# A transformer block with adaptive norms: the output bias is added to the modulated norm instead of as constant rows in y

**Profile.** How to read it: one execution, slowest core, us unless ns; L and a number is a source line. 1 busy time by engine, 2 the same in 40 slices (tenths; PEclk the granted TensorE clock), 3 DMA queues, 4 the chain that set the end, 5 groups by cost and what they waited for, 6 DMA issues and landing times.

```text
span 90.3 us, 1405 instructions
## 1 busy us (share of the span) xinstructions
PE 82.7 (92%) x461; PEld 69.9 (77%) x461; DVE 72.4 (80%) x185; ACT 50.1 (55%) x97; POOL 21.2 (24%) x37
## 2 busy tenths in 40 slices
PE   3989719999999999999999999999999999999950
PEld 3749318898888887877778799988887788999950
DVE  4057699945999999999958397985999999998670
ACT  2200826659999997959904143288977667700000
POOL 3012794430456415300031200346300000000000
PEclk9999555899999999999999999999999999999999
DMA  1699999999600000000000000000000000003341
GB/s 40 134 356 395 380 389 386 404 411 363 200 9 0 0 0 4 0 0 0 7 0 0 0 0 0 0 0 0 0 7 0 0 4 0 0 0 116 123 174 59
DMA packets 5307, 8.95 MB, mean 99 GB/s; under 512 B 818, under 2 KB 2738, under 8 KB 5300
## 3 DMA queue, kind: packets, MB, share of 16 engines
q1 hardware_dynamic: 4720, 8.78, 27.1%
q10 hardware_dynamic: 580, 0.07, 0.5%
HBM read 7.81 MB, written 1.05 MB: 98 GB/s over the span
## 4 chain that ended last, share of the span: by engine, by line
PE 51%; DVE 29%; DMA 7%; issue 4%; ACT 2%; POOL 2%; SPq 1%; DVEq 0%
PE bank L944 23%; PE bank L911 8%; DMA x<-x_in 7%; PE bank L986 6%; PE bank L993 5%; PE bank L907 5%; DVE hm_lo L437 5%; DVE xn L426 3%; DVE stats L411 2%; PE bank L759 2%; PE bank L900 2%; DVE ks L512 2%; DVE hm_hi L433 2%; DVE kc L509 2%; POOL rstd L686 2%
## 5 line engine op out<-in xcount | busy, mean ns | idle before, releaser
L944 PE MATMUL bank<-hm_hi,w12q 128*128 128x512 f32 (+1 forms) x52 | 14.8, 365 | 0.0
L944 PE MATMUL bank<-hm_lo,w12q 128*128 128x512 f32 (+1 forms) x52 | 14.4, 358 | 0.0
L686 POOL TENSOR_TENSOR rstd<-var_eps,minus_half 128x2 f32<-128x2 f32 x8 | 5.6, 697 | 28.5 <-DVE neg_mean L418 28.5
L281 ACT ACTIVATE hm<-bank,mod,scale 128x256 f32<-128x256 f32 x16 | 8.2, 563 | 7.4 <-PE bank L759 4.3
L986 PE MATMUL bank<-w3q,hid_hi 128*128 128x256 f32 x48 | 10.7, 283 | 0.0
L944 PEld LDWEIGHTS bank<-hm_lo,w12q 128*128 128x128 f32 x52 | 9.2, 187 | 1.6
L944 PEld LDWEIGHTS bank<-hm_hi,w12q 128*128 128x128 f32 x52 | 9.0, 188 | 1.4
L386 ACT ACTIVATE sig<-bank 128x512 f32<-128x512 f32 (+1 forms) x12 | 7.1, 594 | 5.1 <-PE bank L944 5.0
L993 PE MATMUL bank<-w3q,hid_lo 128*128 128x256 f32 x40 | 9.9, 283 | 0.0
L986 PEld LDWEIGHTS bank<-w3q,hid_hi 128*128 128x128 f32 x48 | 8.7, 192 | 0.0
L379 ACT ACTIVATE hid_hi<-hid 128x512 fp32r<-128x512 f32 (+1 forms) x12 | 7.6, 633 | 2.0 <-DVE hid L642 1.9
(11 more groups left out here) (107 smaller groups left out, 173.8 us busy)
## 6 DMA issues: line engine op xcount, KB each, us to landing
w<-w_t SPq DMA_DIRECT2D x2, 704.0 KB, 10.6
wm<-wmod SPq DMA_DIRECT2D x1, 768.0 KB, 12.2
out<-x SPq DMA_DIRECT2D x3, 256.0 KB, 2.1
w<-w_t SPq DMA_DIRECT2D x1, 640.0 KB, 12.3
x<-x_in SPq DMA_DIRECT2D x2, 256.0 KB, 5.4
wm<-wmod SPq DMA_DIRECT2D x1, 512.0 KB, 5.6
w_in<-w_in_t SPq DMA_DIRECT2D x1, 512.0 KB, 7.3
x<-x_in SPq DMA_DIRECT2D x1, 512.0 KB, 8.2
```

The costliest lines, as they stand in the source:

```text
L281: nc.scalar.activation(hm[:, k, pair_cols(i)], turn_bank[layer][i][:, k * 2 * P:(k + 1) * 2 * P], ACT.Identity, bias=mod[:, shift_c, k:k + ...
L686: nc.gpsimd.tensor_tensor(rstd[:, layer, pair], var_eps[:, layer, pair], minus_half[:, :], ALU.pow).then_inc(rstd_ready, 1)
L944: last = nc.tensor.matmul(up_bank[n % 3][m][:, cs], w12q[:, k, c0[m]:c0[m] + P], t[:, k, h * N + cs.start:h * N + cs.stop], start=(i == 0 ...
```

**Timings so far.**

| | value |
|---|---|
| time, median of 3 runs | 92.36 us (92.16 to 92.69) |
| the profiled execution | 92.23 us, span 90.3 us |
| mean granted TensorE clock | 0.962 |
| PE busy | 82.7 us (92%) |
| DVE busy | 72.4 us (80%) |
| ACT busy | 50.1 us (55%) |
| POOL busy | 21.2 us (24%) |
| chain that ended last | PE 51%, DVE 29%, DMA 7% |

**Computes.**

```python
h = _layernorm(x) * (1 + ca) + sa
# attention: QKV = h W_in^T + b_in; rotary Q, K; A = sum over tokens of K/|K| * V
Y = einsum(A * Q, W_out) + b_out
x = x + ga * (Y + h)
h = _layernorm(x) * (1 + cb) + sb
# ffn, weights quantised to -1, 0, 1 by their mean size
x = x + gb * (((sigmoid(h w1^T) * (h w2^T)) w3^T))
```

**Patch.** The two selector rows, g2_r and what computes them go, and so does the matmul that put them into y. ScalarE adds b_out in place to hm, one chunk of 1024 columns at a time, after hm_lo is complete; the diagonal product then carries ga * (h + b_out). The products of q with wa now stand ahead of the diagonal ones. The sign pass over w2 moves behind q_pass(1), and the second quantising pass of w2 ahead of the third threshold. Row numbers of rows_src and rows shrink from four to two.

```diff
-            nc.vector.memset(two_rows[:, :].bitcast(F32), 0.0).then_inc(selector_zeroed, 1)
-            for r in (0, 32):
-                nc.vector.memset(two_rows[r:r + 1, :].bitcast(F32), 1.0).then_inc(selector_set, 1)
...
-                if t == 3:
-                    spread_rows(1, bank[6][:, D:2 * D], 1)
-                    nc.scalar.activation(g2_r[:, :], bank[6][0:33, D:2 * D], ACT.Identity).then_inc(g2_hi_ready, 1)
...
             q_cross(0)
-            signs(1)
+            def add_bias(k):
+                nc.scalar.activation(hm[:, k, :], hm[:, k, :], ACT.Identity, bias=bo[:, k:k + 1]).then_inc(hb_ready, 1)
+
+            act.wait_ge(hm_lo_ready, PAIRS)
+            add_bias(0)
             q_pass(0)
             q_cross(1)
+            add_bias(1)
             q_pass(1)
-            spread_rows(3, misc[:, GB_ROW:GB_ROW + D], 3)
+            signs(1)
+            spread_rows(2, misc[:, GB_ROW:GB_ROW + D], 1)
...
-            gate(0, GA, 2)
-            dve.wait_ge(gate_ready, 1)
-            nc.vector.tensor_tensor(rows_src[:, 1, :], rows_src[:, 2, :], bo[:, :], ALU.mult
-                                    ).then_inc(rows_src_ready, 1)
+            gate(0, GA, 0)
...
-            dve.wait_ge(g2_hi_ready, 1)
-            dve.wait_ge(rows_ready, 1)
-            nc.vector.tensor_tensor(g2_r[32:33, :], rows[32:33, 1, :], g2_r[32:33, :].bitcast(F32), ALU.subtract
-                                    ).then_inc(g2_lo_ready, 1)
...
             norm_stats(1, 1)
+            quantise(1, 1, 2)
             threshold(2)
-            quantise(1, 1, 2)
             norm_apply(1, 1)
...
-            pe.wait_ge(rows_src_ready, 1)
-            spread(bank[6][:, D:2 * D], 1).then_inc(rows_spread, 1)
             kv_tiles(3)
...
-                if 0 in tiles:
-                    nc.tensor.matmul(y_bank[i][:, :], two_rows[:, :], g2_r[:, :].unsqueeze(1).to_broadcast([33, 2, D]),
-                                     start=True, stop=False)
-                    pe.wait_ge(gate_at_ready, KC)
+                pe.wait_ge(gate_at_ready, KC)
+                pe.wait_ge(hb_ready, KC)
                 for e in tiles:
+                    t = 2 * i + e
                     for k in range(KC):
-                        t = 2 * i + e
+                        nc.tensor.matmul(y_bank[i][:, e * D:(e + 1) * D], q[:, k, t * P:(t + 1) * P],
+                                         wa[:, k, :], start=(e == 0 and k == 0), stop=False)
+                    for k in range(KC):
                         at = e * D + k * P
-                        nc.tensor.matmul(y_bank[i][:, at:at + P], hm[:, k, t * P:(t + 1) * P], gate_at[:, k, :],
-                                         start=False, stop=False)
-                    for k in range(KC):
-                        t = 2 * i + e
-                        last = nc.tensor.matmul(y_bank[i][:, e * D:(e + 1) * D], q[:, k, t * P:(t + 1) * P],
-                                                wa[:, k, :], start=False, stop=(e == 1 and k == KC - 1))
+                        last = nc.tensor.matmul(y_bank[i][:, at:at + P], hm[:, k, t * P:(t + 1) * P],
+                                                gate_at[:, k, :], start=False, stop=(e == 1 and k == KC - 1))
```

More of the change, by code:

```diff
@@ L77, in adaln_block @@
         minus_half = sb("minus_half", [P, 2])
-        two_rows = sb("two_rows", [33, P], F32R)
         sig_c = sb("sig_c", [P, KC])
@@ L88, in adaln_block @@
         gate_size = sb("gate_size", [P, 2, KC])
-        rows_src = sb("rows_src", [P, 4, KC])
-        shift = sb("shift", [P, KC])
-        rows = sb("rows", [P, 4, D])
+        rows_src = sb("rows_src", [P, 2, KC])
+        rows = sb("rows", [P, 2, D])
         gate_at = sb("gate_at", [P, KC, P])
@@ L136, in adaln_block @@
         kv_sum = early_sb("kv_sum", [P, 2, D])
-        g2_r = early_sb("g2_r", [33, D], F32R)
         a = early_sb("a", [P, KC])
@@ L170, in adaln_block @@
         out_stored = sem("out_stored")
-        g2_hi_ready, g2_lo_ready, selector_zeroed, selector_set = (
-            sem("g2_hi_ready"), sem("g2_lo_ready"), sem("selector_zeroed"), sem("selector_set"))
+        hb_ready = sem("hb_ready")
         brow_zeroed, exponent_set, ones_set = sem("brow_zeroed"), sem("exponent_set"), sem("ones_set")
@@ L177, in adaln_block @@
             sem("mod_summed"), sem("mod_a_ready"), sem("mod_ga_ready"), sem("mod_b_ready"))
-        gate_parts, gate_sized, gate_ready, shift_ready, rows_src_ready = (
-            sem("gate_parts"), sem("gate_sized"), sem("gate_ready"), sem("shift_ready"), sem("rows_src_ready"))
+        gate_parts, gate_sized, gate_ready = sem("gate_parts"), sem("gate_sized"), sem("gate_ready")
         rows_spread, rows_ready = sem("rows_spread"), sem("rows_ready")
@@ L341, in _ @@
                 if t == 4:
-                    spread_rows(2, bank[3][:, 0:D], 2)
+                    spread_rows(1, bank[3][:, 0:D], 0)
                 if t == 5:
@@ L400, in _ @@
             nc.vector.memset(brow[:, :], 0.0).then_inc(brow_zeroed, 1)
-            nc.vector.memset(two_rows[:, :].bitcast(F32), 0.0).then_inc(selector_zeroed, 1)
-            dve.wait_ge(selector_zeroed, 1)
-            for r in (0, 32):
-                nc.vector.memset(two_rows[r:r + 1, :].bitcast(F32), 1.0).then_inc(selector_set, 1)
             def norm_stats(layer, i):
@@ L481, in _ @@
             nc.vector.tensor_copy(mod[:, GA, :], misc_cols(GA, SB)).then_inc(mod_ga_ready, 1)
-            dve.wait_ge(bcol_loaded, 32)
-            dve.wait_ge(mod_a_ready, 2)
             dve.wait_ge(mod_ga_ready, 1)
-            gate(0, GA, 2)
-            dve.wait_ge(gate_ready, 1)
-            nc.vector.tensor_tensor(rows_src[:, 1, :], rows_src[:, 2, :], bo[:, :], ALU.mult
-                                    ).then_inc(rows_src_ready, 1)
+            gate(0, GA, 0)
             def quantise(i, k0, k1):
@@ L542, in _ @@
             dve.wait_ge(ident_loaded, 16)
+            dve.wait_ge(gate_ready, 1)
             for k in range(KC):
-                nc.vector.tensor_scalar(gate_at[:, k, :], ident[:, :], rows_src[:, 2, k:k + 1], None, ALU.mult
+                nc.vector.tensor_scalar(gate_at[:, k, :], ident[:, :], rows_src[:, 0, k:k + 1], None, ALU.mult
                                         ).then_inc(gate_at_ready, 1)
@@ L591, in _ @@
             dve.wait_ge(mod_b_ready, 3)
-            gate(1, GB, 3)
+            gate(1, GB, 1)
             q_sum(0)
@@ L599, in _ @@
             dve.wait_ge(w_out_loaded, 16)
-            dve.wait_ge(rows_ready, 2)
+            dve.wait_ge(rows_ready, 1)
             for k in range(KC):
-                nc.vector.scalar_tensor_tensor(wa[:, k, :], w_out[:, k, :], a[:, k:k + 1], rows[:, 2, :],
+                nc.vector.scalar_tensor_tensor(wa[:, k, :], w_out[:, k, :], a[:, k:k + 1], rows[:, 0, :],
                                                ALU.mult, ALU.mult).then_inc(wa_ready, 1)
@@ L664, in _ @@
             hid_lo_part(len(ORDER) - 1)
-            dve.wait_ge(rows_ready, 3)
+            dve.wait_ge(rows_ready, 2)
             for t in range(TILES):
                 dve.wait_ge(down_done, t + 1)
-                nc.vector.tensor_tensor(x[:, t, :], down_bank[t][:, 0:D], rows[:, 3, :], ALU.mult
+                nc.vector.tensor_tensor(x[:, t, :], down_bank[t][:, 0:D], rows[:, 1, :], ALU.mult
                                         ).then_inc(ffn_scaled, 1)
@@ L812, in a_columns @@
             def a_columns():
-                pe.wait_ge(g2_hi_ready, 1)
                 pe.wait_ge(kv_rot_ready, PAIRS)
@@ L852, in _ @@
             pe.wait_ge(hm_ready, KC * PAIRS)
-            spread(bank[3][:, 0:D], 2).then_inc(rows_spread, 1)
+            pe.wait_ge(gate_ready, 1)
+            spread(bank[3][:, 0:D], 0).then_inc(rows_spread, 1)
             kv_tiles(5)
@@ L880, in _ @@
             gamma(1)
-            pe.wait_ge(rows_ready, 2)
+            pe.wait_ge(rows_ready, 1)
             q_part(0, 1, q_pass_done)
@@ L888, in _ @@
             pe.wait_ge(thr_ready, 2)
-            spread(misc[:, GB_ROW:GB_ROW + D], 3).then_inc(rows_spread, 1)
+            spread(misc[:, GB_ROW:GB_ROW + D], 1).then_inc(rows_spread, 1)
             def y_pair(i, *tiles):
@@ L916, in _ @@
             pe.wait_ge(wa_ready, KC)
-            pe.wait_ge(selector_set, 2)
-            pe.wait_ge(g2_lo_ready, 1)
             for i in range(3):
                 y_pair(i, 0, 1)
-            pe.wait_ge(rows_ready, 3)
+            pe.wait_ge(rows_ready, 2)
             gamma(2)
```

**Predicted.** TensorE's matmuls were taken to bound the kernel during y, with VectorE's wa setting its start. Savings of 1.7 + 0.4 us, with 0.1 for the change-over, made 2.2 off 92.36: 90.2 us, range 89.6 to 91.2.

**After the run.** New time over old: 0.971, so faster.

| | before | after | ratio, 95% interval |
|---|---|---|---|
| first comparison, median | 92.37 us (92.16 to 92.69) | 90.54 us (89.42 to 91.48) | 0.971 (0.964 to 0.977) |
| second comparison, median | 92.45 us (92.21 to 93.51) | 89.83 us (89.46 to 90.26) | 0.971 (0.964 to 0.978) |

The ratio of the first comparison leaves out two runs of the changed kernel, 91.48 and 91.14 us, whose granted TensorE clock was 0.942 and 0.943; that is why its median lies above what the ratio gives. A ratio of 0.971 on 92.4 us is 2.7 us, with 2.1 to 3.3 by the interval. The same comes out at equal clock: the four runs of before at 0.981 took 92.21 to 92.43 us, the four runs of after at 0.976 to 0.981 took 89.42 to 89.94.

The account below looks back on a forecast made before the run.

Parts of the forecast that it names:

- The row products: While y is formed: four constant-row matmuls hold the TensorE chain for 0.43 us each, together 1.7 us, all saved.
- the change-over: In y, behind the row products: a shorter change-over on TensorE was to give 0.1 us in all.
- The start of y: Ahead of y: without VectorE's 0.41 us subtraction wa is ready about 0.4 us earlier, provided TensorE's spreading in front follows.
- the spread of the bias row: On TensorE ahead of y: it goes too, but off the path, so no saving was counted.
- The bias passes: ScalarE ahead of y: two passes, an estimated 1.0 us each, end near 40.5 or 40.2, just meeting y at 40.4.
- The way to a slower kernel: Ahead of y: bias passes stretch to 2.4 us each, y starts 2.3 later, 92.9 us results; slower had chance 0.03.
- The quantising pass: VectorE, third threshold: fills a 1.70 us wait, frees the next norm by about its length; TensorE only keeps up.

Follow-up runs that it names:

- second comparison: The changed kernel measured again with no edit, beside three follow-up kernels on one chip: 89.83 us, ratio 0.971 (0.964 to 0.978).

**Why the prediction was right, and which terms were mis-sized.**

The change took 2.7 us off 92.4 (2.1 to 3.3 by the interval); the forecast was 2.2 off and 90.2 us, and the medians were 90.54 and 89.83. y stands below for the stage of TensorE that forms the gated attention output: per pair of tiles one row product (before), two groups of four matmuls of hm with a diagonal, and two groups of four of q with wa (the output weights, scaled by VectorE). A spread is two matmuls that turn columns into a row on all partitions. Starts are counted from the second K/V stage, which is TensorE's first product of K and V behind the first pair of tiles.

**Main cause.** The four products of a 33-row selector with two constant rows are gone from TensorE's list while TensorE is the chain. With these four matmuls alone left out of the kernel before, it took 90.35 us, ratio 0.976 (0.970 to 0.983), and y lasted 12.35 us instead of 14.51. That is 2.2 (1.6 to 2.8) of the 2.7 us.

**The row products: right mechanism, mis-sized term.** The prediction took the 0.43 us that the chain gives each and 0.1, for which it named no row, for the change-over behind all of them, 1.8 in sum. Measured were 2.16 us with them alone left out, and 2.40 between the traces of before and after. The missing piece was in the rows beside: the four diagonal matmuls right behind a row product took 0.64 us on the chain, the same four elsewhere 0.45. A price read from an instruction's own link leaves out what it does to its neighbour; the period of the repeating unit has both, 3.25 us a pair before and 2.62 after. The timeline of the kernel before shows how: the row product's weight load starts only as the stream ahead ends, and the load behind it only 0.43 us later.

```profile
44.04 0.18 PEld L900 LDWEIGHTS bank<-g_r,two_rows 33*128 33x128 f32 x1 [0.33 <-issue]
44.47 0.52 PEld L907 LDWEIGHTS bank<-gate_at,hm 128*128 128x128 f32 x4 [0.25 <-issue]
```

Elsewhere in y a group of loads follows with no idle time noted ahead of it. With TensorE's wait moved from between the two loads to the front, the kernel took 92.7 us, ratio 1.004, with the same 0.25 us idle four times, so it is not the wait. Whether the 33 rows or the change between the fp32r and the fp32 product make the gap was not tried. Elsewhere in this kernel neither shows a gap by itself: no idle time stands ahead of the loads of the spread at 40.09, fp32 behind the fp32r products of Q, nor ahead of the 64-row loads at 50.65, which are fp32 behind fp32. The Trainium skill, "TensorE: Matmul & The Clock Gate", section "Step-by-step: what each phase is for", says that a weight load is pulled ahead of running matmuls if their row groups do not conflict or if it goes to the background weight buffer. The loads of the 128-row products agree (one starts 0.2 us ahead of its matmul), those around the row product do not (0.01 us ahead or less).

**The start of y: right size, half of it by another path.** The prediction had VectorE alone set it, with 0.41 us to win from one subtraction, and put the spread of the bias row, two matmuls of TensorE, off the path. y's first load started 0.21 us earlier on the clock of the traces (40.58 against 40.79), although the second K/V stage had started 0.24 later (19.99 against 19.75): 0.45 us relative to it, about the 0.4 of the forecast. But with the subtraction alone left out, the same count gives 0.25 us, the idle time ahead of that load only fell from 0.34 to 0.17, and TensorE's own list was then the last to end. That kernel took 92.03 us, ratio 0.995 (0.990 to 0.999), 0.5 us less (0.1 to 0.9). The other 0.20 us is the spread: from the second K/V stage to the spread of ga, TensorE took 5.60 or 5.61 us in the four traces of kernels that have it, and 5.37 in three of the four that do not. In the fourth TensorE stood waiting for ScalarE in that stretch. Once VectorE is out of the way, TensorE's list is the chain, and the spread is on it. No run left out the spread alone, and the three traces that keep both differ by themselves, with y's first load 20.85 to 21.23 us behind that stage, so the halves are good to about 0.2 us.

**The bias passes: right, by a small margin.** ScalarE's two passes that add the bias to hm were to end near 40.2 to 40.5 and just meet y. The second ended at 40.46, 0.3 us behind wa, and was the last to release y; in the trace with the quantising pass put back wa was the last, 0.3 us behind it. One took 1.15 us instead of the 1.0 worked out by columns from the sign pass. Without the passes y's first load came 0.19 us earlier, but the time was not lower (90.29 us, ratio 0.975, 0.968 to 0.982). The way to a slower kernel, passes stretched to 2.4 us, did not come about.

**The quantising pass: right that it brings nothing of its own.** It filled VectorE's wait for the threshold, 1.70 us before and 0.22 after. Put back behind the threshold in the changed kernel, it gave 89.66 us, no difference that can be measured; the turn that needs the norm pass then came 0.15 us late on the chain. The move was to free the norm pass by about its own length, 0.95 us; the norm pass began 0.54 us earlier with it (49.53 against 50.07), 0.20 of the rest being a wait for GpSimd's rstd.

**What to carry to other kernels.**

Price a TensorE instruction that is to go by the period of the group that it stands in, not by its own link: here a small product of few rows cost 0.63 us of the period where its link said 0.43. A constant that enters through such a product may be folded into an operand by an engine with room, if the passes end before the consumer's other inputs; put them in the gaps between the passes that the chain needs, and see which of the inputs ends last. When a neighbour engine's small operation lies on the chain, what it gives is capped by how far the next engine's own list lies behind it: a subtraction of 0.41 us gave some 0.25 here by the traces. So what goes from that list as well, off the path until then, has to be priced anew: here two small matmuls gave the other 0.2.

**What the runs showed of the hardware.**

The weight load of 33 rows and 128 columns took about as long as those of 128 rows and 128 columns beside it in y: 183 ns against 190 and 191. The Trainium skill, "TensorE: Matmul & The Clock Gate", section "LDWEIGHTS (loading the stationary operand)", says that the columns count and not the rows; this case's trace agrees.

In the trace of before and both of the changed kernel, the granted clock falls to its lower level of 1.2 GHz between 8.5 and 10 us, while TensorE is busy, behind a run of one-column products (6.8 to 8.8 us). It stays there while TensorE waits for the first norm, until 13.1 to 13.2, and where it rises again differs from run to run of one kernel. From 9 to 20 us (columns: the stretch, its length, busy time of PE, PEld, DVE, ACT and POOL, granted clock, DMA share, GB/s) the first trace of the changed kernel (span 88.8) had

```profile
9.00:20.00 11.00, 9.11 (x31) 7.00 (x29) 8.60 (x23) 6.42 (x11) 6.54 (x8) 0.55 1.05 393
```

and the second (span 87.9)

```profile
9.00:20.00 11.00, 7.89 (x39) 6.46 (x37) 8.89 (x26) 6.34 (x11) 6.51 (x8) 0.69 1.05 395
```

In the first, the second K/V stage began at 20.94 and y at 41.60, in the second at 19.99 and 40.66: the 0.94 us was lost ahead of that stage. Runs of before show the same split: 93.3 to 93.5 us at a clock of 0.940 to 0.942 (with one of 92.54 at 0.938, and one of 92.8 at 0.937 on another chip), 92.2 to 92.4 at 0.981. So a spread of some 1 us goes with where the clock rises, with or without the change, and runs are to be compared at equal clock. The clock is not all of it: runs of before at 0.993 to 1.0 took 92.54 to 92.61 us, those at 0.981 on the same two chips 92.01 to 92.55. In a trace at 1.0, of the changed kernel with its quantising pass put back, the second K/V stage began at 19.40, but y only at 40.53, as the weight loads stood waiting for ScalarE and VectorE in between (0.28, 0.41, 0.41 and 0.24 us).
